# Convolution layer: taps on four engines, an image without padding columns, loads issued six groups ahead

## The diff under test

Two of the eight taps are now multiplied by ScalarE and summed on GpSimd together with the centre term, into a buffer `part`. VectorE adds four taps to `part`, in place. TensorE transposes `part` back and adds the last two taps to it in PSUM, with matmuls of the image against diagonal matrices of the taps. The image has its two border rows but no border columns, so the taps beside the centre column work on 63 of the 64 columns. There is an image buffer for each image of the batch, and all sixteen groups run in one block with unrolled code. Loads have four slots and are issued six groups ahead in the queue, the first two ahead of the taps. In loads and stores a partition holds four consecutive tokens.

```diff
--- before.py
+++ after.py
@@ -1409,6 +1409,15 @@
     G = N // 8
     NP = N + 2
+    GROUPS_ALL = B * G
+    X_SLOTS = 4
+    TAPS = [(dy, dx) for dy in range(3) for dx in range(3) if (dy, dx) != (1, 1)]
+    DIAG = [(dy, dx) for dy, dx in TAPS if dx == 1]
+    PROD, SUMS = [(0, 0), (0, 2)], [(1, 0), (1, 2), (2, 0), (2, 2)]
+    PARTS = 3
+    NS, NPR, NPS = len(SUMS) * KC, len(PROD) * KC, len(PROD) * KC
     with ExitStack() as ctx:
         def sb(what, shape):
             return ctx.enter_context(nc.sbuf_tensor(f"conv_{what}", shape, F32))
@@ -1419,156 +1428,174 @@
         psum = ctx.enter_context(nc.psum_tensor("conv_psum", [P, 8, BANK], F32))
         eye = consts["eye"][:, :]
         tap = sb("tap", [P, KC, 9])
-        image = sb("image", [P, KC, NP * NP])
-        x_in = [sb(f"x_in{k}", [P, 4, E]) for k in range(2)]
-        acc = [sb(f"acc{k}", [P, KC, BANK]) for k in range(2)]
-        prod = [sb(f"prod{k}", [P, 2, KC, BANK]) for k in range(2)]
+        diag = sb("diag", [P, KC, len(DIAG), P])
+        image = [sb(f"image{b}", [P, KC, NP * N]) for b in range(B)]
+        x_in = [sb(f"x_in{k}", [P, 4, E]) for k in range(X_SLOTS)]
+        prod = [sb(f"prod{k}", [P, len(PROD), KC, BANK]) for k in range(2)]
+        part = [sb(f"part{k}", [P, KC, BANK]) for k in range(PARTS)]
         tile = [sb(f"tile{k}", [P, 4, E]) for k in range(2)]
...
-        credit(nc, s.values())
...
+        img = [im[:, :, :].rearrange("p k (r c) -> p k r c", c=N) for im in image]
+        taps_in, cleared, diag_made, xT_mm, image_copy, products, parts, summed, back_mm, back_copy = (
+            sem(k) for k in ("taps_in", "cleared", "diag_made", "xT_mm", "image_copy", "products", "parts", "summed",
+                             "back_mm", "back_copy"))
+        stored = [sem(f"out{k}") for k in range(2)]
+        x_loaded = [sem(f"x_in{k}") for k in range(X_SLOTS)]
         toks = x.rearrange("b (g i) j c -> b g (i j) c", g=G)
         out_toks = out.rearrange("b (g i) j c -> b g (i j) c", g=G)
+        def window(g, k, dy, dx):
+            first = (g % G) * 8 + dy
+            return img[g // G][:, k, first:first + 8, max(dx - 1, 0):min(N + dx - 1, N)]
+        def rows(of, dx=1):
+            return of.rearrange("p (r c) -> p r c", c=N)[:, :, max(1 - dx, 0):min(N + 1 - dx, N)]
+        def rows_ready(g):
+            return (g + 1 if g % G == G - 1 else g + 2) * KC
         with nc.Block() as block:
             @block.sync
             def _(sp):
+                def load(g):
+                    if g >= X_SLOTS:
+                        sp.wait_ge(xT_mm, g - X_SLOTS + 1)
+                    sp.dma_start(x_in[g % X_SLOTS][:, :, :], toks[g // G, g % G].rearrange("(p t) c -> p t c", p=P)
+                                 ).then_inc(x_loaded[g % X_SLOTS], 16)
+                for g in range(2):
+                    load(g)
                 for k in range(KC):
...
-                sp.wait_ge(s["taps_in"], 16 * KC + CREDIT)
+                    sp.dma_start(tap[:, k, :], taps.rearrange("a b (k p) -> k p (a b)", p=P)[k], allow_slow_non_contiguous=True).then_inc(taps_in, 16)
+                for g in range(2, 6):
+                    load(g)
+                for g in range(GROUPS_ALL):
+                    if g + 6 < GROUPS_ALL:
+                        load(g + 6)
+                    sp.wait_ge(back_copy, g + 1)
+                    sp.dma_start(out_toks[g // G, g % G].rearrange("(p t) c -> p t c", p=P), tile[g % 2][:, :, :]).then_inc(stored[g % 2], 16)
+                for k in range(2):
+                    sp.wait_ge(stored[k], GROUPS_ALL // 2 * 16)
+            @block.tensor
+            def _(pe):
+                def into_image(g):
+                    pe.wait_ge(x_loaded[g % X_SLOTS], (g // X_SLOTS + 1) * 16)
+                    if g >= 2:
+                        pe.wait_ge(image_copy, (g - 1) * KC)
+                    for k in range(KC):
+                        for t in range(4):
+                            mm = nc.tensor.transpose(psum[:, 2 * (g % 2) + k, t * P:t * P + P], x_in[g % X_SLOTS][:, t, k * P:k * P + P], eye)
+                    mm.then_inc(xT_mm, 1)
+                def back(g):
+                    if g >= 2:
+                        pe.wait_ge(back_copy, g - 1)
+                    if g == 0:
+                        pe.wait_ge(diag_made, KC * len(DIAG))
+                    pe.wait_ge(image_copy, rows_ready(g))
+                    pe.wait_ge(summed, (g + 1) * NS)
+                    for t in range(4):
+                        for k in range(KC):
+                            to = psum[:, 4 + 2 * (g % 2) + t // 2, (t % 2) * E + k * P:(t % 2) * E + k * P + P]
+                            nc.tensor.transpose(to, part[g % PARTS][:, k, t:BANK:4], eye)
+                            for q, (dy, dx) in enumerate(DIAG):
+                                first = ((g % G) * 8 + dy) * N
+                                mm = nc.tensor.matmul(to, image[g // G][:, k, first + t:first + BANK:4], diag[:, k, q, :],
+                                                      start=False, stop=(q == len(DIAG) - 1), skip_group_check=True)
+                    mm.then_inc(back_mm, 1)
+                for g in range(3):
+                    into_image(g)
+                for g in range(GROUPS_ALL):
+                    if g + 3 < GROUPS_ALL:
+                        into_image(g + 3)
+                    back(g)
+            @block.scalar
+            def _(act):
+                def into_image(g):
+                    act.wait_ge(xT_mm, g + 1)
+                    for k in range(KC):
+                        nc.scalar.activation(image[g // G][:, k, ((g % G) * 8 + 1) * N:((g % G) * 8 + 9) * N].rearrange("p (n t) -> p n t", t=4),
+                                             psum[:, 2 * (g % 2) + k, :].rearrange("p (t n) -> p n t", t=4), ACT.Copy).then_inc(image_copy, 1)
+                def multiply(g):
+                    act.wait_ge(image_copy, rows_ready(g))
+                    if g >= 2:
+                        act.wait_ge(parts, (g - 1) * NPS)
+                    for q, (dy, dx) in enumerate(PROD):
+                        for k in range(KC):
+                            nc.scalar.activation(rows(prod[g % 2][:, q, k, :], dx), window(g, k, dy, dx), ACT.Copy,
+                                                 scale=tap[:, k, dy * 3 + dx:dy * 3 + dx + 1]).then_inc(products, 1)
+                def send(g):
+                    act.wait_ge(back_mm, g + 1)
+                    if g >= 2:
+                        act.wait_ge(stored[g % 2], g // 2 * 16)
+                    nc.scalar.activation(tile[g % 2][:, :, :].rearrange("p t c -> p (t c)"),
+                                         psum[:, 4 + 2 * (g % 2):6 + 2 * (g % 2), :].rearrange("p a n -> p (a n)"), ACT.Copy
+                                         ).then_inc(back_copy, 1)
+                act.wait_ge(cleared, B * 2 + 2 * len(PROD))
+                for g in range(2):
+                    into_image(g)
+                act.wait_ge(taps_in, 16 * KC)
+                multiply(0)
+                into_image(2)
+                multiply(1)
+                for k in range(KC):
+                    for q, (dy, dx) in enumerate(DIAG):
+                        nc.scalar.activation(diag[:, k, q, :], eye, ACT.Copy, scale=tap[:, k, dy * 3 + dx:dy * 3 + dx + 1]
+                                             ).then_inc(diag_made, 1)
+                for g in range(GROUPS_ALL):
+                    if g + 3 < GROUPS_ALL:
+                        into_image(g + 3)
+                    if g + 2 < GROUPS_ALL:
+                        multiply(g + 2)
+                    if g >= 1:
+                        send(g - 1)
+                send(GROUPS_ALL - 1)
             @block.gpsimd
             def _(pool):
...
+                for g in range(GROUPS_ALL):
+                    for k in range(KC):
+                        pool.wait_ge(products, g * NPR + k + 1)
+                        if g >= PARTS:
+                            pool.wait_ge(back_mm, g - PARTS + 1)
+                        nc.gpsimd.tensor_tensor(rows(part[g % PARTS][:, k, :]), rows(prod[g % 2][:, 0, k, :]), window(g, k, 1, 1), ALU.add
+                                                ).then_inc(parts, 1)
+                    for k in range(KC):
+                        pool.wait_ge(products, g * NPR + KC + k + 1)
+                        pool.wait_ge(parts, g * NPS + k + 1)
+                        nc.gpsimd.tensor_tensor(part[g % PARTS][:, k, :], part[g % PARTS][:, k, :], prod[g % 2][:, 1, k, :], ALU.add
+                                                ).then_inc(parts, 1)
             @block.vector
             def _(dve):
...
-        PROD = TAPS[-2:]
-        SUMS = TAPS[:-2]
...
-        with nc.Fori(0, B) as b:
...
-                        sp.dma_start(out_toks[bass.ds(b, 1), bass.ds(i, 1)].rearrange("a g (t p) c -> p (a g t) c", p=P),
...
-                        load(Step(half, g), g)
...
```

(77 more changed lines are left out.)

## What the kernel has to compute

```python
    x = _L0_conv_ref(x, ...)
    x = _L1_conv_ref(x, ...)
    x = _L2_conv_ref(x, ...)
    x = _L3_conv_ref(x, L3_conv_kernel)

    def _L3_conv_ref(x, kernel):            # kernel: (3, 3, 256)
        n = kernel.shape[0]
        ch = kernel.shape[2]
        mask = jnp.ones((n, n, 1), dtype=kernel.dtype).at[n // 2, n // 2, 0].set(0.0)
        k = kernel * mask
        k_hwio = k[:, :, None, :]
        out = jax.lax.conv_general_dilated(x, k_hwio, window_strides=(1, 1), padding='SAME',
              dimension_numbers=('NHWC', 'HWIO', 'NHWC'), feature_group_count=ch)
        return out + x
```

## Where the time went without the edit

| | |
|---|---|
| time, median of 3 | 4855.36 us (4848.96 to 4860.93) |
| the profiled execution | 4864.34 us, span 4862.7 us |
| PE busy over the span | 4500.4 us, 93% |
| DVE busy over the span | 3415.4 us, 70% |
| last tap load and memset block issued at | 4677.25 us |
| end of the span | 4862.7 us |

### Its profile

The page is one execution under the profiler, slowest core; times in us unless marked ns, Lnnn a source line. Parts: engine busy times, 40 slices in busy tenths (PEclk is TensorE's granted clock), DMA queues, the critical chain, the costliest instruction groups (busy, mean ns, idle before and its releaser), DMA issues. The chain is left out here.

```text
span 4862.7 us, 211919 instructions
## 1 busy us (share of the span) xinstructions
PE 4500.4 (93%) x88240; PEld 3844.9 (79%) x88240; DVE 3415.4 (70%) x5606; ACT 2494.3 (51%) x6334; POOL 2182.3 (45%) x1193
## 2 busy tenths in 40 slices
PE   8899978999958999999699999998899978999966
PEld 7788867888847888888678888887788867788856
DVE  3799954899945666666556666663699953899966
ACT  4577744677624434334343443443577744677733
POOL 0799941999931000000300000000699950999920
PEclk9999989999979999999899999999999989999978
DMA  3000021000021000000300000002000012000012
GB/s 91 19 25 26 25 59 50 23 25 26 24 79 57 13 16 16 13 16 13 98 27 13 16 16 13 16 11 84 25 25 25 25 49 61 23 25 25 25 60 86
DMA packets 189073, 165.80 MB, mean 34 GB/s; under 512 B 26576, under 2 KB 183760, under 8 KB 188880
## 3 DMA queue, kind: packets, MB, share of 16 engines
q1 hardware_dynamic: 188880, 163.09, 11.1%
HBM read 112.69 MB, written 50.33 MB: 34 GB/s over the span
## 5 line engine op out<-in xcount | busy, mean ns | idle before, releaser
L830 POOL TENSOR_TENSOR tri_work<-tri_v,tri_work 128x1024 f32<-128x1024 f32 x768 | 1803.1, 2376 | 69.9 <-PE tri_psum L573 67.5
L749 DVE TENSOR_TENSOR tri_work<-tri_v,tri_psum 128x1024 f32<-128x1024 f32 x1280 | 1505.4, 1217 | 182.1 <-PE tri_psum L573 168.4
L573 PE MATMUL tri_psum<-tri_work 128*32 128x64 f32 x65536 | 1114.6, 222 | 44.5 <-issue 23.9
L573 PEld LDWEIGHTS tri_psum<-tri_work 128*32 128x32 f32 x65536 | 971.4, 110 | 205.1 <-issue 76.0
L1320 ACT ACTIVATE global_work<-global_psum,global_work 128x512 f32<-128x512 f32 x512 | 351.6, 687 | 936.8 <-PE global_psum L1270 936.8
L1289 PE MATMUL global_psum<-global_v_parts,global_pT_high 128*128 128x512 f32 x2048 | 774.1, 413 | 7.7 <-DVE global_pT_low L1381 4.1
L1363 DVE TENSOR_REDUCE global_work<-global_work 128x1 f32<-128x512 f32 x512 | 349.5, 683 | 446.2 <-ACT global_work L1320 446.2
L1402 POOL TENSOR_TENSOR global_work<-global_work,global_bp 128x256 f32<-128x256 f32 x64 | 47.1, 736 | 1327.9 <-DVE global_work L1357 1327.9
L1292 PE MATMUL global_psum<-global_v_parts,global_pT_low 128*128 128x256 f32 x2048 | 574.6, 281 | 0.0
L1289 PEld LDWEIGHTS global_psum<-global_v_parts,global_pT_high 128*128 128x128 f32 x2048 | 385.6, 188 | 102.8 <-DVE global_pT_low L1381 23.3
L1270 PE MATMUL global_psum<-global_k_high,global_q_high 128*128 128x512 f32 x1024 | 422.0, 412 | 12.5 <-DVE global_q_low L1340 12.0
(11 more groups left out here) (155 smaller groups left out, 7116.5 us busy)
## 6 DMA issues: line engine op xcount, KB each, us to landing
tri_work<-in_x SPq DMA_DIRECT2D x192, 128.0 KB, 2.0
tri_work<-x SPq DMA_DIRECT2D x192, 128.0 KB, 2.0
x<-tri_work SPq DMA_DIRECT2D x128, 128.0 KB, 1.7
tri_work<-in_x SPq DMA_DIRECT2D x128, 64.0 KB, 2.2
global_work<-x SPq DMA_DIRECT2D x16, 512.0 KB, 4.5
xn<-global_work SPq DMA_DIRECT2D x16, 512.0 KB, 5.0
qT<-global_work SPq DMA_DIRECT2D x32, 256.0 KB, 2.2
global_work<-qT SPq DMA_DIRECT2D x64, 128.0 KB, 2.2
```

The source lines that it names most:

```text
L573: mm = nc.tensor.matmul(psum[32 * g:32 * g + 32, OW, to:to + N], v1_diag[:, at_diag:at_diag + 32], src[:, at_ * N:at_ * N + N], start=(u = ...
L749: nc.vector.tensor_tensor(prod_d[k % 2].rearrange("p (d j) -> p d j", d=CU), v2[:, c:c + CU, :], psum[:, A[n.slot], head * N:(head + 1) * ...
L830: nc.gpsimd.tensor_tensor(prod_p[k % 2].rearrange("p (d j) -> p d j", d=CU), v2[:, c:c + CU, :], a_sb[n.slot][:, h * N:(h + 1) * N].unsque ...
```

## A guess before measuring

VectorE bounded the old convolution's steady part; afterwards four near-balanced engines, TensorE last, take 6.0 us a group. First group 29 us, fifteen more 90, end 5: 124 us instead of 185, so 4794, rounded to 4796 us, range 4775 to 4832.

## Timing with the edit

The edit hardly moved the run time (-0.19%).

The changed kernel takes 4843.17 us (median of 13 runs, 4837.66 to 4848.45) against 4851.95 us before, measured beside it: a ratio of 0.9981, with a 95% interval from 0.9974 to 0.9988. That is 9 us less, far less than the 61 us of the prediction.

The account below looks back on a forecast made before the run.

Parts of the forecast that it names:

- the 5 to 6 us forecast: Convolution, per group: VectorE 5.2 us, TensorE 5.5 to 6.4 us by clock; 6.0 us a group expected with handoffs.
- TensorE's passes: TensorE, per group: 48 passes, 5.5 us at 0.115 us (clock 0.97) or 6.4 us at 0.133 us (0.86).
- the 16-byte steps: Untried 16-byte strides in the convolution: the reason 4794 us was rounded up to 4796 us.
- VectorE and GpSimd side by side: Convolution, per group: eight VectorE operations, 5.2 us; four 512-wide GpSimd additions at 1.3 us, 5.1 us.
- the high case for shared SBUF traffic: GpSimd and VectorE sharing SBUF traffic: 8 us a group, 4824 us; makes the range's high side wider.
- The sum: Convolution: first group turned back after 29 us, fifteen more 90 us, last copy and store 5 us: 124 us, not 185.
- The gap between the two images: Convolution, between the batch's two images: the gap was claimed to go; no separate size given.
- ScalarE's price of 4.4 us a group: ScalarE, per group: keeps seven operations of about 0.63 us, 4.4 us.
- The forecast direction: Whole kernel: faster by over 0.3%, chance 0.89; 61 us less, 4796 us predicted.
- The gain forecast from lighter groups: Convolution's steady part: VectorE goes from twelve operations, about 8 us a group, to eight, 5.2 us; group expected at 6.0 us.
- all four engines within 20% of each other: Convolution, per group: TensorE 5.5 to 6.4 us, VectorE 5.2, GpSimd 5.1, ScalarE 4.4; TensorE last.
- The prediction's rival: TensorE stays at clock 0.50: 11.2 us a group, kernel ends near 4875 us; slower by over 0.3%: 0.05.

## Afterwards

### Why the prediction was wrong

The direction was right and the size was not. The main cause is that two engines, TensorE and VectorE, each took about 9.2 us a group in place of the 5 to 6 us forecast. That is more than the 8.0 us that VectorE worked on a group before, and more than the 8.9 us at which its groups then followed each other. With both costs taken away (TensorE reading neighbouring columns, GpSimd adding 16 columns in place of 512) the kernel took 4770.83 us, 0.9829 of the time before; with only the first away it took 4837.91 us and with only the second 4831.64 us, against 4843.17 us for the change as it is.

- **TensorE's passes: mis-sized, and the first step that failed.** The prediction priced 48 passes a group at 0.115 us, 5.5 us in all, from rows of the old kernel, in which TensorE reads neighbouring columns. The change lets 40 of the 48 load weights from every fourth column, because four consecutive tokens share a partition in loads and stores. Those passes took 0.208 us at full clock, so a group took 9.19 us. With neighbouring columns a pass took 0.11 us. The prediction named the 16-byte steps and gave them 2 us in all; they cost TensorE some 3.8 us in every group.
- **VectorE and GpSimd side by side: mis-sized.** The prediction counted eight VectorE operations at 0.645 us, 5.2 us, and four additions on GpSimd at 1.3 us, 5.1 us, as if they ran in parallel, and gave 8 us a group as the high case for shared SBUF traffic. The trace shows 9.3 us. While both work they take turns, one operation of each in about 1.68 us, where alone they take 0.65 and 1.25 us. Four such pairs (6.7 us) and four free VectorE operations (2.6 us) are 9.3 us. With GpSimd cut to 16 columns the eight operations took 5.5 us. The prediction said itself that its rows for GpSimd, with a VectorE that reads one operand from PSUM beside it, could not show this; here both tensor operands lie in SBUF. The trace before bears that out: in its layers ahead of the convolution 994 VectorE multiplications of 1024 columns, with one operand in PSUM, lay all but wholly beside a GpSimd multiplication and took 1.22 us each, as did the 15 that lay apart from one.
- **The sum.** Forecast: 29 us to the end of the first group, 90 us for fifteen more, 5 us at the end, 124 us. Measured from the first load: 36.6 us, 137.2 us (9.15 us a group) and 4.2 us, 178.0 us. So of the 54 us by which the convolution missed its forecast 47 us lie in the steady groups, and 7.6 us in the first, where VectorE spent 13 us beside GpSimd.
- **What was right.** The gap between the two images is gone (VectorE stood idle 19.7 us there before), and ScalarE's price of 4.4 us a group holds (38.5 us in 80). The forecast direction rests on the gap alone: the sixteen groups became 6.5 us longer in all, the end 5.7 us, and the first VectorE operation came no earlier (14.3 us after the first issue, 14.2 us before), although loads no longer wait for the taps. That leaves 7.4 us of the 19.7 us in the profiled executions. The gain forecast from lighter groups did not come.
- **What was wrong beside the main cause.** The prediction had all four engines within 20% of each other. They were not: in 80 us of the steady part TensorE and VectorE worked all but 1 us, GpSimd 59 us and ScalarE 38.5 us.
- **The prediction's rival did not come.** It was that TensorE stays at clock 0.50 and takes 11.2 us a group. The clock was 0.98 in the steady part; a pass at nearly the price of the low clock came from the steps between columns instead.

The Trainium skill, page "SBUF — State Buffer", section "Who interferes with whom", says that a VectorE instruction with two SBUF inputs contends with a GpSimd instruction that reads SBUF. The Trainium skill says on that page, section "Summary: rules for kernel authors", that the second of the two to issue is blocked until the first has finished. The trace agrees in kind, as the one-for-one pairs show, but not in size: a pair took 1.68 us and not the 1.90 us of the two alone, one after the other. That it is the reading that is shared was not tried here.

### What to carry to other kernels

Price an instruction from rows with the same access pattern, not only the same shape: for fp32 weight loads a step of 16 bytes between columns nearly doubled the pass. Work moved from VectorE to GpSimd was not free parallel work here, where both read their operands from SBUF; count a pair as one slow operation. When a change balances engines, two bounds can lie at the same height, and then removing one shows almost nothing: take both away before judging either. Count a wait that goes round the engines as a bound too: with TensorE's columns put side by side no engine was full, and a group still took 9.5 us.

### What the runs showed of the hardware that was not expected

A TensorE pass of 128 columns in fp32 took 0.111 us with 4-byte steps in the weights, 0.117 us with 8-byte steps and 0.208 us with 16-byte steps, all at full clock. The weight load itself took 143, 195 and 302 ns (medians of the transposes), the matmul 273 ns each time. The Trainium skill, page "SBUF — State Buffer", section "Door 1: The DMA port swizzle", says that SBUF has lines of 16 bytes and that full bandwidth needs at least two accesses a line. The three prices agree with that. The Trainium skill also says there that one can step by 4 fp32 words for free, and here that step cost 0.097 us a pass.

VectorE and GpSimd, both on SBUF operands, slowed each other in alternation: VectorE's operation went from 0.65 to about 1.68 us, GpSimd's from 1.25 to 1.69 us.
